# Four blocks of nodes share a PSUM bank in 32-row groups between the layers of a graph network

**Profiler page.** One profiled execution on the slowest core, in us unless ns is written; L12 is line 12 of the kernel. 1 busy time (PEld: TensorE's weight loads), 2 busy tenths in 40 slices (PEclk: granted clock), 3 DMA queues, 4 the chain that ended last, 5 costly groups with the idle time before them and its releaser, 6 DMA issues.

```text
span 7704.7 us, 196975 instructions
## 1 busy us (share of the span) xinstructions
PE 7579.8 (98%) x61932; PEld 6713.8 (87%) x61932; DVE 6762.5 (88%) x13536; ACT 5155.3 (67%) x15772; POOL 5603.9 (73%) x5593
## 2 busy tenths in 40 slices
PE   6999999999999999999999999989999999999999
PEld 5999999999998599999999999949999999999994
DVE  7999999999998499999999999949999999999992
ACT  4666667777776466777777777736777777777772
POOL 4777777777776577777777777747777777777771
PEclk9999999999999699999999999969999999999995
DMA  2111111111111011111111111101111111111110
GB/s 57 31 31 31 31 31 31 31 31 31 31 31 28 16 31 31 31 31 31 31 31 31 31 31 31 29 15 31 31 31 31 31 31 31 31 31 31 31 31 11
DMA packets 617665, 232.34 MB, mean 30 GB/s; under 512 B 430737, under 2 KB 616308, under 8 KB 617360
## 3 DMA queue, kind: packets, MB, share of 16 engines
q1 hardware_dynamic: 442224, 186.48, 9.4%
q0 software_dynamic: 175392, 45.25, 8.4%
HBM read 225.27 MB, written 5.94 MB: 30 GB/s over the span
## 4 chain that ended last, share of the span: by engine, by line
PE 64%; POOL 1%; issue 1%; DVE 0%; DMA 0%; DVEq 0%; ACT 0%; POOLq 0%
PE ps_p L461 51%; PE ps_g L490 6%; PE ps_g L502 2%; PE ps_g L501 1%; PE ps_p L545 1%; PE ps_p L546 1%; POOL zxs L378 1%; PE ps_g L560 1%; PE ps_g L558 0%; DMA zxs<-h_table,src_s 0%; DMA h_table<-h_rows 0%; DVE zxs L829 0%; DVE hots_a L787 0%; DVE h_rows L978 0%; DVE h_rows L980 0%
## 5 line engine op out<-in xcount | busy, mean ns | idle before, releaser
L378 POOL DMA_INDIRECT zxs<-h_table,src_s x5481 | 5494.7, 1003 | 1773.7 <-issue 1731.7
L461 PE MATMUL ps_p<-h_split,hots_a 125*128 125x320 f32 x23490 | 3660.2, 313 | 56.7 <-DVE hots_a L787 56.7
L461 PEld LDWEIGHTS ps_p<-h_split,hots_a 125*128 125x128 f32 x23490 | 3454.4, 188 | 222.2 <-issue 210.6
L596 ACT ACTIVATE hots_b<-code_s,rowpart_neg 125x256 fp32r<-125x256 f16 x3915 | 1650.3, 497 | 2175.8 <-PE ps_p L461 2141.0
L461 PE MATMUL ps_p<-h_split,hots_b 125*128 125x320 f32 x15660 | 2505.7, 314 | 0.1
L461 PEld LDWEIGHTS ps_p<-h_split,hots_b 125*128 125x128 f32 x15660 | 2299.0, 188 | 182.8 <-ACT hots_b L602 157.3
L610 ACT ACTIVATE onehot<-iota,fact_s 128x32 f32<-128x32 f32 x9396 | 2069.0, 307 | 0.0
L787 DVE TENSOR_SCALAR hots_a<-code_s,rowpart 125x384 fp32r<-125x384 f16 x3915 | 1405.3, 425 | 296.6 <-PE ps_p L461 292.7
L829 DVE TENSOR_TENSOR zxs<-attr_s,zxs 128x384 f32<-128x384 f32 x3132 | 1538.1, 553 | 102.0 <-DMA zxs<-h_table,src_s 6.6
L802 DVE TENSOR_TENSOR picked<-ps_p,masks 128x960 f32<-128x960 f32 (+1 forms) x1566 | 1544.2, 986 | 44.2 <-issue 13.3
L602 ACT ACTIVATE hots_b<-hots_b 125x1280 fp32r<-125x1280 f32 x783 | 984.8, 1258 | 0.0
(11 more groups left out here) (98 smaller groups left out, 1565.8 us busy)
## 6 DMA issues: line engine op xcount, KB each, us to landing
code_s<-code_table SPq DMA_DIRECT2D x783, 156.2 KB
zxs<-h_table,src_s POOLq DMA_INDIRECT x5481
attr_s<-in_edge_attr SPq DMA_DIRECT2D x783, 48.0 KB
src_s<-in_src SPq DMA_DIRECT2D x783, 6.0 KB
fact_s<-facts_table SPq DMA_DIRECT2D x783, 9.0 KB
facts_table<-g_sum SPq DMA_DIRECT2D x1, 2349.0 KB, 7.0
h_table<-h_rows SPq DMA_DIRECT2D x3, 781.2 KB
g_sum<-in_dst SPq DMA_DIRECT2D x1, 1566.0 KB, 23.8
```

The lines of the kernel that those rows point to most:

```text
L378: pool.indirect_dma_start(out=to, out_offset=None, in_=h_table, in_offset=bass.IndirectOffsetOnAxis(ap=rows[:, t:t + 1], axis=0)).then_inc ...
L461: last = mm(ps_p[:, bank, 0:PART * D], hot[:, m, k * P:(k + 1) * P], h_split[:, h, m, :], start=(m == 0 and h == 0), stop=(m == PARTS - 1 ...
L596: last = nc.scalar.activation(hot_b[:, m, :], code_s[j][:, TRIPLE * P:], ACT.Abs, bias=rowpart_neg[0:ROWS, m:m + 1])
```

**Starting point.**

| | us |
|---|---|
| median of 3 runs (lowest, highest) | 7708.39 (7708.33, 7733.57) |
| the profiled execution, its own time | 7706.47 |
| its span in the trace | 7704.7 |
| TensorE matmul, busy | 7579.8 (98%) |
| VectorE, busy | 6762.5 (88%) |
| GpSimd, busy | 5603.9 (73%) |
| ScalarE, busy | 5155.3 (67%) |

**Reference program.**

```python
h = jnp.maximum(_layernorm(x, axis=-1), 0.0)
src, dst = (edge_index[0], edge_index[1])
for i in range(N_LAYERS - 1):
    h = _nnconv(h, src, dst, edge_attr, edge_w[i], edge_b[i], root_w[i], root_b[i])
    h = _batchnorm(h, bn_gamma[i], bn_beta[i])
    h = jax.nn.relu(h)
h = _nnconv(h, src, dst, edge_attr, edge_w[-1], edge_b[-1], root_w[-1], root_b[-1])
h = jax.nn.relu(h)
return x + (h @ pred_w + pred_b)

def _nnconv(x, src, dst, edge_attr, ew, eb, rw, rb):
    W = (edge_attr @ ew + eb).reshape(edge_attr.shape[0], x.shape[1], rw.shape[1])
    msg = jnp.einsum('ei,eio->eo', x[src], W)
    agg = jax.ops.segment_sum(msg, dst, num_segments=x.shape[0])
    return agg + x @ rw + rb

def _batchnorm(x, gamma, beta):
    mean = jnp.mean(x, axis=0)
    var = jnp.mean(jnp.square(x - mean), axis=0)
    return (x - mean) * jax.lax.rsqrt(var + BN_EPS) * gamma + beta
```

**Change tried.** A turn is four blocks side by side in one PSUM bank, each in its own group of 32 rows (`GW`, of which 16 carry numbers); seven turns hold the 25 blocks, the seventh only one. `nodes` takes the same shape, and the weights are laid out for it by the host: the root weights as a matrix with four blocks on its diagonal, the others padded to 32 columns. The seven results stay in seven banks. The statistics of the four groups are combined by two matmuls with one column (means, then variances); ScalarE normalizes straight from PSUM into `nodes`; TensorE turns four pieces of 125 columns back per turn; VectorE copies them to `h_rows` and splits them; each turn is written to `h_table` by its own DMA, and after the third layer to `out`. The first codes of the next layer are made before the statistics. `h_rows` lies in a slot of the loop's buffer `zxs`, `x_sum` in the first 16 rows of its tile, and preparation at the start is in another order, with GpSimd clearing `g_sum`.

The diff, cut to its core (removed lines that the functions above show are left out in part):

```diff
+    TURNS = -(-NBLOCKS // GROUPS)
+    TCOLS = GROUPS * BCOLS
...
-        node_rows = sb("node_rows", [48, N + WIDE])
-        nodes, x_sum = node_rows[0:D, :], node_rows[32:32 + D, :]
...
+        x_all = sb("x_all", [P, N + WIDE])
+        x_sum = x_all[0:D, :]
         g_sum = sb("g_sum", [FD, N + WIDE])
-        taken_cols = [0]
-        def early(rows, cols):
-            taken_cols[0] += cols
...
+        nodes = sb("nodes", [P, TURNS * NB])
...
-        h_rows = sb("h_rows", [ROWS, COLS, D])
...
+        squares = picked[0:ROWS, 0:COLS * D].rearrange("p (j d) -> p j d", d=D)
+        x_rows = zxs[0:ROWS, 0, 0:COLS * D].rearrange("p (j d) -> p j d", d=D)
+        h_rows = zxs[0:ROWS, SLOTS - 1, 0:COLS * D].rearrange("p (j d) -> p j d", d=D)
...
+        def groups(q):
+            return range(min(GROUPS, NBLOCKS - q * GROUPS))
+        def rows(q):
+            return len(groups(q)) * GW
+        def turn_bank(q):
+            return ps_p[:, q, :] if q < BANKS else ps_g[:, q - BANKS, :]
+        def turn_nodes(q):
+            return nodes[0:rows(q), q * NB:(q + 1) * NB]
+        def turn_cols(q):
+            return slice(q * TCOLS, min((q + 1) * TCOLS, COLS))
+        def turn_rows(t, q):
+            return t[:, turn_cols(q), :].rearrange("p (g k) d -> p g k d", k=BCOLS)
+        def turned_back(q, width):
+            return turn_bank(q)[0:ROWS, 0:BCOLS * len(groups(q)) * width] \
+                .rearrange("p (k g o) -> p g k o", k=BCOLS, o=width)[:, :, :, 0:D]
+        mean_all, var_all = ps_g[:, SLOTS - 1, 0:1], ps_g[:, SLOTS - 1, 1:2]
...
-                    sp.wait_ge(s_rows, layer + 1)
-                    sp.dma_start(rows_of(h_table), h_rows[:]).then_inc(s_table, 16)
+                    for q in range(TURNS):
+                        sp.wait_ge(s_backed, (layer - 1) * TURNS + q + 1)
+                        sp.dma_start(rows_of(h_table)[:, turn_cols(q), :], h_rows[:, turn_cols(q), :]) \
+                          .then_inc(s_table, 16)
...
-            sp.wait_ge(s_fin, 1)
-            sp.dma_start(rows_of(out), h_rows[:]).then_inc(s_out, 16)
-            sp.wait_ge(s_out, 16)
+            for q in range(TURNS):
+                sp.wait_ge(s_backed, (LAYERS - 1) * TURNS + q + 1)
+                sp.dma_start(rows_of(out)[:, turn_cols(q), :], h_rows[:, turn_cols(q), :]).then_inc(s_out, 16)
+            sp.wait_ge(s_out, 16 * TURNS)
         @block.gpsimd
         def _(pool):
-            pool.memset(node_rows[:], 0.0)
...
+                        pool.wait_ge(s_bases, 1)
+                        pool.memset(g_sum[:], 0.0).then_inc(s_clear, 1)
...
-                    for b in range(NBLOCKS):
-                        pool.wait_ge(s_apply, layer * NBLOCKS + b + 1)
-                        if layer or b:
-                            pool.wait_ge(s_cleared, layer * NBLOCKS + b)
-                        pool.memset(by_col(g_sum)[:, cols(b), :], 0.0).then_inc(s_half, 1)
-                        pool.wait_ge(s_half, layer * NBLOCKS + b + 1)
-                        pool.memset(by_col(x_sum)[:, cols(b), :], 0.0).then_inc(s_cleared, 1)
+                    for q in range(TURNS):
+                        n = layer * TURNS + q
+                        pool.wait_ge(s_apply, n + 1)
+                        if n:
+                            pool.wait_ge(s_cleared, n)
+                        turn_of = lambda t: t[:, 0:N].rearrange("q (p j) -> q p j", j=COLS)[:, :, turn_cols(q)]
+                        pool.memset(turn_of(g_sum), 0.0).then_inc(s_half, 1)
+                        pool.wait_ge(s_half, n + 1)
+                        pool.memset(turn_of(x_sum), 0.0).then_inc(s_cleared, 1)
...
-            for b in range(NBLOCKS):
-                if b >= SLOTS:
-                    pe.wait_ge(s_turned, b - SLOTS + 1)
-                for q in range(BCOLS):
-                    last = nc.tensor.transpose(ps_g[0:D, b % SLOTS, q * ROWS:(q + 1) * ROWS],
-                                               h_rows[:, b * BCOLS + q, :], ident[0:ROWS, 0:ROWS])
+            for q in range(TURNS):
+                if q >= SLOTS:
+                    pe.wait_ge(s_turned, q - SLOTS + 1)
+                for k in range(BCOLS):
+                    for g in groups(q):
+                        last = mm(ps_g[g * GW:g * GW + D, q % SLOTS, k * ROWS:(k + 1) * ROWS],
+                                  h_rows[:, q * TCOLS + g * BCOLS + k, :], ident[0:ROWS, 0:ROWS], start=True, stop=True)
...
-                def apply_step(b):
-                    n = layer * NBLOCKS + b
-                    if b >= BANKS:
-                        pe.wait_ge(s_evict, n - BANKS + 1)
+                pe.wait_ge(s_weights, 6 * 16)
+                for q in range(TURNS):
+                    at = lambda g: turn_bank(q)[g * GW:(g + 1) * GW, 0:NB]
+                    block_cols = lambda g: slice((q * GROUPS + g) * BCOLS, (q * GROUPS + g + 1) * BCOLS)
+                    n = rows(q)
+                    mm(turn_bank(q)[0:n, 0:NB], w_root[0:n, layer, 0:n], turn_nodes(q), start=True, stop=False)
+                    for g in groups(q):
+                        mm(at(g), w_feat[:, layer, :], by_col(g_sum)[:, block_cols(g), :], start=False, stop=False)
+                    for g in groups(q):
+                        last = mm(at(g), w_x[:, layer, :], by_col(x_sum)[:, block_cols(g), :], start=False, stop=True)
+                    last.then_inc(s_apply, 1)
+                if layer < LAYERS - 1:
+                    sum_rows = by_share[:].rearrange("p g o -> p (g o)")
+                    pe.wait_ge(s_bn, (layer + 1) * BN_STEPS)
+                    mm(mean_all, sum_rows, bn_mv[:, 0:1], start=True, stop=True).then_inc(s_mean, 1)
+                    pe.wait_ge(s_row, 4 * (layer + 1))
+                    mm(var_all, sum_rows, bn_row[:, 1:2], start=True, stop=True).then_inc(s_var, 1)
+                for q in range(TURNS):
+                    pe.wait_ge(s_norm, layer * TURNS + q + 1)
+                    n = rows(q)
+                    o = GW if layer < LAYERS - 1 else D
+                    o *= len(groups(q))
+                    for k in range(BCOLS):
+                        to = turn_bank(q)[0:ROWS, k * o:(k + 1) * o]
+                        of = turn_nodes(q)[:, k * ROWS:(k + 1) * ROWS]
                         if layer < LAYERS - 1:
-                            pe.wait_ge(s_bn, layer * (NBLOCKS + 2) + b - BANKS + 1)
-                    mm(apply_bank(b), w_feat[:, layer, :], by_col(g_sum)[:, cols(b), :], start=True, stop=False)
-                    mm(apply_bank(b), w_node[:, layer, :], by_col(node_rows)[:, cols(b), :],
...
+                            last = nc.tensor.transpose(to, of, ident[0:n, 0:n])
                         else:
-                            last = mm(to, of, w_pred[:], start=True, stop=True)
+                            last = mm(to, of, w_pred[0:n, 0:o], start=True, stop=True)
                     last.then_inc(s_back, 1)
-                apply_step(0)
-                for b in range(1, NBLOCKS):
-                    apply_step(b)
...
-                for b in range(NBLOCKS):
-                    act.wait_ge(s_apply, layer * NBLOCKS + b + 1)
-                    nc.scalar.activation(by_col(nodes)[:, cols(b), :],
-                                         apply_bank(b).rearrange("q (j p) -> q j p", p=ROWS),
-                                         ACT.Identity if layer < LAYERS - 1 else ACT.Relu,
-                                         bias=b_root[:, layer:layer + 1]).then_inc(s_evict, 1)
                 if layer < LAYERS - 1:
-                    act.wait_ge(s_bn, (layer + 1) * (NBLOCKS + 2))
-                    nc.scalar.activation(bn_s[:, 1:2], bn_s[:, 0:1], ACT.Sqrt).then_inc(s_bn_std, 1)
-                    act.wait_ge(s_bn_done, 5 * (layer + 1))
...
+                    hots(0, 0, True, layer + 1)
+                    act.wait_ge(s_var, layer + 1)
+                    nc.scalar.activation(bn_s[:, 2:3], var_all, ACT.Sqrt, bias=bn_eps[:]).then_inc(s_std, 1)
+                    act.wait_ge(s_coef, 3 * (layer + 1))
+                    scale, shift = bn_s[:, 4:5], bn_s[:, 5:6]
+                for q in range(TURNS):
+                    act.wait_ge(s_apply, layer * TURNS + q + 1)
+                    at, n = turn_bank(q)[0:rows(q), 0:NB], rows(q)
+                    if layer < LAYERS - 1:
+                        nc.scalar.activation(turn_nodes(q), at, ACT.Relu, scale=scale[0:n], bias=shift[0:n]) \
+                            .then_inc(s_norm, 1)
...
+            split_of = lambda h, js: h_split[:, h, :, :].rearrange("b m c -> b (m c)")[:, js.start * D:js.stop * D]
+            rows_flat = lambda js: h_rows[:, js, :].rearrange("b j d -> b (j d)")
+            def split(js, n):
+                v.tensor_copy(split_of(0, js), rows_flat(js)).then_inc(s_split, 1)
+                dve.wait_ge(s_split, n + 1)
+                v.tensor_tensor(split_of(1, js), rows_flat(js), split_of(0, js), ALU.subtract).then_inc(s_split, 1)
```

(142 more changed lines are left out.)

294 lines of the change are left out of this document (116 added, 178 removed).

**Outcome.** Slower: a run takes 6.7% more time than it did.

| | us |
|---|---|
| predicted (range) | 7470 (7425 to 7530) |
| before, median of 4 runs (lowest, highest) | 7719.00 (7708.33, 7733.57) |
| after, median of 4 runs (lowest, highest) | 8231.51 (8224.55, 8234.79) |
| ratio after to before, 95% interval | 1.0666, 1.0648 to 1.0684 |

The account below looks back on a forecast made before the run. TensorE was taken to bound the kernel where the change acts. Savings of 146 (between layers), 80 (end) and 12 us (start), 238 together, from 7708 gave 7470 us, range 7425 to 7530 us.

Parts of the forecast that it names:

- The 783 rounds of the loop keep their work.: Loop of all layers: its 783 rounds, nearly all of the remaining time, were to keep their work.
- the strongest way to a slower kernel: Loop: new places of sums and rows make each 9.15 us round 0.34 us longer, adding 266 us: 7736 us.
- A slower kernel: Whole kernel: chance 0.02 for slower, beside 0.96 for faster by over 0.5% and 0.02 for within 0.5%.
- The four row groups overlap, a turn takes three matmul times.: Between layers: nine matmuls a turn take three matmul times, 5.7 us, 40 us for seven; without overlap about 7675 us.
- Between the layers: 73 us saved twice.: At each of two layer boundaries: next pick starts after about 58 us instead of 131.2, saving 73 us.
- GpSimd's clearing: Between layers: GpSimd clears 25 blocks twice at 0.98 us, 49 us, just inside the stretch.
- The end: 80 us saved.: End of the kernel, same 25 blocks: some 135 us become 55, saving 80 us.
- The start: 12 us saved.: Start, where VectorE is full: less turning and a clearing moved to GpSimd save 12 us.

**Why the prediction was wrong.**

**The main cause, which was not foreseen.** In the changed kernel the second and the third layer's loops run in rounds (one chunk of edges each) of 10.70 instead of 9.15 us, 802 us in all, because in 514 of the 522 rounds one of GpSimd's seven gathers takes about 2.6 instead of 0.94 us: it is held until VectorE's run of five one-hot instructions (1.72 us) is over. GpSimd is then the last to be ready, VectorE waits about 2.3 us for gathered rows before its products, and TensorE is idle for 14% of the time. With nothing changed but that VectorE waits for the end of its add before this run, 0.1 to 0.2 us more between the two, the kernel took 7444.5 us instead of 8231.5 us. With the one-hot instructions left out, which also gives VectorE less to do, it took 7429.8 us, and no gather over 1.32 us was left in the second layer's loop.

**It takes two things, both of them side effects of the change.** First, a late entry. The next layer's first codes are made ahead of the statistics, and TensorE begins its picks 4.44 us before GpSimd's first gather, where it was 2.75 us. VectorE then waits for rows before the products, and therefore no longer for TensorE before the one-hot run, a wait that left a break of about 0.4 us. When GpSimd was given a lead of three chunks, the kernel took 7483.0 us; when only the first codes were made after the split again, 7433.7 us (the picks then began 2.04 us ahead of the gather). Second, an unbroken run. With the x sums on rows 0 to 15 instead of 32 to 47, VectorE's two adds to the sums follow each other in 0.20 instead of 0.30 us, and the one-hot run comes right behind. With only these sums back on rows 32 to 47 the kernel took 7447.3 us. Neither suffices alone. The kernels with the lead and with the first codes put back had the sums on rows 0 to 15 and were fast. The kernel before, with its gathers made late in two different ways, took 7721.6 and 7734.9 us and never had a gather over 1.59 us; in the second of these VectorE waited for gathers through nearly the whole third layer, and a round took 9.22 us. So being late costs 0.07 us a round, and being held costs 1.55 us. With both together the slow rounds are not certain either: with the first codes put back and three chunks of gathers made late, the second layer's loop ran in rounds of 10.69 us and the third's in 9.15 us (7846.3 us).

**What may lie behind it.** The Trainium skill, page "SBUF — State Buffer", section "Who interferes with whom", says that GpSimd and VectorE share a pair of ports to SBUF, that a `tensor_scalar` can take them for one whole instruction, that the other engine then "**fully blocks**", and that a DMA whose descriptors GpSimd has to write can be stalled by it. The held gather in this trace agrees (2.64 us instead of 0.94 us). But here it waited for five instructions in a row, 1.72 us, and not for one. In nine traces 775 of 810 one-hot runs without a break ahead of them met a gather of over 1.4 us, and none of 6,122 with one. A break of 0.1 to 0.2 us also puts the run later behind the gather, and no run tells these two apart. The section also takes it (by inference) that a `tensor_tensor` with two SBUF inputs does not stall such a gather; here 391 of the 446 gathers of the changed kernel that began within 0.2 us behind VectorE's products took 1.17 to 1.34 us instead of 0.94 us. The ports themselves show in no run here.

**"The 783 rounds of the loop keep their work."** True, and the wrong thing to ask. This is the step that failed: equal work was taken for equal time. The trace of before had the warning. GpSimd's seven gathers, with the 0.30 us between them, filled the whole 9.15 us, and hardly any of its idle time (42 of 1774 us) was anything but its own issue, so the loop had two limits at once, and the change moved the phase between them. What the prediction called the strongest way to a slower kernel, each round longer by the new places of sums and rows, was half the cause: it was put at 0.34 us in 783 rounds and came as 1.54 us in 522, and only together with the late entry, which the prediction did not think of. A slower kernel got a chance of 0.02.

**The four row groups overlap, a turn takes three matmul times.** Right: at a granted clock of 0.50 four feature matmuls take 1.90 us, as one did before. From the second turn on the granted clock was 0.91 and then 1.00. Only the root matmul gained by it (1.04 us for 1.93 us); the groups of four still take 1.87 us, and so does the lone feature matmul of the seventh turn (1.85 us at a granted clock of 1.00). The feature matmul reads every hundredth column of the sums and the root matmul reads neighbouring ones; whether this is why, no run shows. A full turn takes 4.78 us instead of the forecast 5.7 us, and that part was luck: the prediction had counted on the lower clock.

**Between the layers: 73 us saved twice.** Right in mechanism, and more came: 82.7 and 82.6 us. The first of the two took 48.5 us instead of 58: the seven turns 34 us (forecast 40), statistics and coefficients 5 (5), normalizing, turning back and splitting 10 (13). GpSimd's clearing, forecast at 49 us, took about 3.5 us a turn and ended with the turns.

**The end: 80 us saved.** 102.5 us. The stretch had been 151 us and not 135, and became 48.5 us and not 55. Before, its blocks took 5.6 us there instead of 4.7 us, since the multiplication by the prediction weights (1.9 us) took the place of the plain turning back (1.0 us).

**The start: 12 us saved.** 6.3 us, with the first loop.

So the sum of the parts was a little low (238 us against 274 us), and with the held gathers gone by one wait more a round the kernel does end in the forecast range: 7444.5 us.

**What to carry to other kernels.**

Where the trace shows two engines each filling a round to the last tenth of a microsecond, a change outside the loop can set which of them is late, and here that lasted for 522 rounds. Compare the rounds before and after first, then the first rounds behind the change. Here two things helped: a lead for the engine that can't catch up (7483.0 us, with the wait for it), or a break in the other one's run. One wait of 0.1 to 0.2 us in each round was worth 787 us (8231.5 less 7444.5).

**What the runs showed of the hardware that was not expected.**

- A wait more made a loop faster: with VectorE waiting for its own add, rounds went from 10.70 to 9.15 us in the second layer and to 9.19 us in the third.
- VectorE's two adds started 0.20 us apart with both targets on rows from 0 on, and 0.29 us apart with the second on rows 32 to 47.
- Groups of four matmuls of 500 columns in four row groups took 1.90 us at a granted clock of 0.50 and 1.87 us at 1.00, while the root matmul of 500 columns went from 1.93 to 1.04 us. One feature matmul alone took 1.85 us at 1.00.
- Of 446 gathers that began within 0.2 us behind VectorE's products (two inputs from SBUF), 391 took 1.17 to 1.34 us and 55 took under 1 us.
- A gather that began 0.79 us before the one-hot run was let through (1.10 us), and one that began 0.80 us before was held (2.64 us). What decides there, and why the hold spans five instructions, stays open.
- The same three late chunks caught the second layer (rounds of 10.69 us) and let the third go after two held gathers, in one kernel.
